# One ring of eight PSUM banks, and the first rope product kept in its bank

### Which function is being tuned?

```python
xn = layernorm(x)                       # x: 2 x 1024 x 512, float32
q, k = rope(xn @ wq), rope(xn @ wk)     # 32 query heads, 8 key/value heads of 128
v = xn @ wv
s = softmax(mask(q @ k.T / sqrt(128))) @ v @ wo   # key at most 127 places back
g = silu(bitlinear(int8_quant(up * relu(gate) ** 2), w_down))
    # gate, up = bitlinear(int4_quant(xn), w_gate / w_up), 1376 wide, ternary weights
out = x + s * g
```

### What was edited?

- All eight banks form one ring. Which bank each product takes is planned in the program from two tables: how long the product takes on TensorE (`TAKES`), and how long afterwards its bank stays held (`HELD`). A product takes the bank that the plan has back first.
- Scores, transposes of probabilities, values, output and the first transposes of x claim their banks from that ring and give them back by the bank's own semaphore. Scores are released bank by bank, no longer as a pair.
- `rotate_a` writes its product into the bank that it read; `rotate` adds `rot_b` to the bank, writes `rot_a` and only then frees the bank.
- The order of instructions on each engine's program stays; `transpose_p(n + 1)` stands in front of `output(n)` as before.

```diff
-RING = (5, 6, 7)
+RING = range(8)
...
+TAKES = {"x0": 0.5, "x": 0.5, "total": 0.2, "w": 0.5, "q": 0.3, "g": 0.9, "t": 0.45, "d": 2.4, "v": 0.5, "p": 0.45, "pv": 1.4,
+         "wo": 2.75, "s": 0.7}
+HELD = {"x0": 4.0, "x": 2.5, "total": 1.0, "w": 2.0, "q": 1.5, "g": 2.5, "t": 1.5, "d": 4.0, "v": 2.0, "p": 2.5, "pv": 2.5,
+        "wo": 5.0, "s": 5.0}
+HALF = 1.4
 def ring_places():
...
     def begin(key):
-        b = min((b for b in RING if b not in opened), key=closed.get)
+        b = min((b for b in RING if b not in opened), key=back.get)
         spot[key] = (b, turns[b])
         turns[b] += 1
         opened.add(b)
-    def end(key):
-        now[0] += 1
-        closed[spot[key][0]] = now[0]
+        now[0] = max(now[0], back[b])
+
+    def end(key, takes, held):
+        now[0] += takes
+        back[spot[key][0]] = now[0] + held
         opened.discard(spot[key][0])
...
     # in the plan, per tile n (it, j):
+                piece(piece_at(it, j, 0), 6.0)
+                piece(piece_at(it, j, 1), 14.0 if j == 0 else 5.0)
...
+            elif place == "B":
+                whole(("pv", n))
+                if n + 2 < TPB * ITERS:
+                    scores(n + 2)
+            elif place == "C":
+                piece(piece_at(it, j, 2), 7.0)
+                if n + 1 < TPB * ITERS:
+                    whole(("p", n + 1))
+            else:
+                whole(("wo", n))
...
     def scores(tile, block, j):
-                wait(pe, s_merged, tile)
...
+                    key = ("s", tile, h // 2)
+                    bank = claim(key) if h % 2 == 0 else bank_of(key)
...
     def transpose_p(tile, it, j):
+                key = ("p", tile)
+                bank = claim(key)
                 pe.wait_ge(s_prob, tile + 1)
-                wait(pe, s_ptc, tile)
-                wait(pe, s_ptp, (TPB - 1) * it + max(j - 1, 0))
...
     def values(tile, it, j):
-                wait(pe, s_ohi, tile)
-                wait(pe, s_olo, tile)
+                bank = claim(key)
...
     def output(tile, it, j):
-                pe.wait_ge(s_olo, tile + 1)
-                wait(pe, s_acc, tile)
+                key = ("wo", tile)
+                bank = claim(key)
+                freed(pe, ("pv", tile))
...
     def rotate_a(block, par, c):
                 dve.wait_ge(s_swap, 2 * (r + 1))
+                dve.tensor_tensor(bank_of(key)[:, :], bank_of(key)[:, :], cos_sin[:, 0, par * BLK:(par + 1) * BLK],
+                                  ALU.mult).then_inc(s_rot_a, 1)
+
+            def rotate(block, par, c):
+                key, r, slot = ("chunk", block, c), QK * block + c, (par + c) % 2
+                dve.wait_ge(s_rot_b, r + 1)
+                dve.wait_ge(s_rot_a, r + 1)
                 wait(dve, s_qklo, r - 1)
-                dve.tensor_tensor(rot_a[:, slot, :], bank_of(key)[:, :], cos_sin[:, 0, par * BLK:(par + 1) * BLK],
-                                  ALU.mult).then_inc(free_sem(key), 1)
...
-                freed(dve, ("chunk", block, c))
-                dve.tensor_tensor(rot_a[:, slot, :], rot_a[:, slot, :], rot_b[:, slot, :], ALU.add).then_inc(s_rot, 1)
+                dve.tensor_tensor(rot_a[:, slot, :], bank_of(key)[:, :], rot_b[:, slot, :], ALU.add).then_inc(free_sem(key), 1)
...
     def merge(tile, j):
-                dve.wait_ge(s_cur, 2 * (tile + 1))
                 for b in range(2):
+                    key = ("s", tile, b)
+                    dve.wait_ge(s_cur, 2 * tile + b + 1)
...
-                    ins = dve.copy_predicated(prob[:, j % 2, 2 * b:2 * b + 2, :], mask, src)
-                ins.then_inc(s_merged, 1)
+                    dve.copy_predicated(prob[:, j % 2, 2 * b:2 * b + 2, :], mask, src).then_inc(free_sem(key), 1)
```

More of the change, by code:

```diff
@@ L144 @@
 PSUM_JOBS = ("x", "total", "w", "q", "g", "t", "d")
+TAKES = {"x0": 0.5, "x": 0.5, "total": 0.2, "w": 0.5, "q": 0.3, "g": 0.9, "t": 0.45, "d": 2.4, "v": 0.5, "p": 0.45, "pv": 1.4,
[3 more added lines that the diff above has]
+HALF = 1.4
 def ring_places():
-    spot, turns, closed, opened, now = {}, {b: 0 for b in RING}, {b: -1 - b for b in RING}, set(), [0]
+    spot, turns, back, opened, now = {}, {b: 0 for b in RING}, {b: 0.0 for b in RING}, set(), [0.0]
     def begin(key):
-        b = min((b for b in RING if b not in opened), key=closed.get)
+        b = min((b for b in RING if b not in opened), key=back.get)
         spot[key] = (b, turns[b])
@@ L163, in whole, with piece, chunk, scores @@
         begin(key)
-        end(key)
-    def piece(p):
+        end(key, TAKES[key[0]], HELD[key[0]])
+    def piece(p, held):
         if p is not None:
[L168 to L172, removed]
+            key = ("chunk", p[1], p[3])
+            if p[4] == 0:
+                begin(key)
+                now[0] += HALF
+            else:
+                end(key, HALF, held)
+    def chunk(block, c):
+        for half in range(2):
+            piece((0, block, block, c, half), 3.0)
+    def scores(tile):
+        for b in range(2):
+            whole(("s", tile, b))
+    for t in range(TPB):
+        if t in (TPK, TPK + 2):
+            chunk(0, (t - TPK) // 2)
+        whole(("x0", t))
+    for c in range(2, NCH):
+        chunk(0, c)
+    chunk(1, 0)
+    scores(0)
     whole(("v", 0))
-    whole(("chunk", 1, 1))
+    scores(1)
+    chunk(1, 1)
+    whole(("p", 0))
     for n in range(TPB * ITERS):
@@ L289, in build_kernel @@
     s_row = [sem(f"s_row{t}") for t in range(TPK)]
-    s_bn, s_var, s_root, s_xn, s_xtr, s_xhi, s_xlo = (
-        sem(n) for n in ("s_bn", "s_var", "s_root", "s_xn", "s_xtr", "s_xhi", "s_xlo"))
+    s_bn, s_var, s_root, s_xn, s_xhi = (sem(n) for n in ("s_bn", "s_var", "s_root", "s_xn", "s_xhi"))
     s_xt, s_abs, s_vq, s_qz, s_q4 = (sem(n) for n in ("s_xt", "s_abs", "s_vq", "s_qz", "s_q4"))
@@ L330, in free_sem, with scored @@
         return s_freed[SPOT[key][0]]
+    def scored(eng, tile):
+        filled(eng, ("s", tile, 1))
     def heads(t):
@@ L411, in store_s @@
             def store_s(j):
-                sp.wait_ge(s_acc, TPB * (KV_HEADS - 1) + j + 1)
+                freed(sp, ("wo", TPB * (KV_HEADS - 1) + j))
                 sp.dma_start(s_dram[rows_of(j), :], acc[:, j, :]).then_inc(s_store[j], 16)
@@ L505, in _ @@
                 if it == 0 and j == 0:
-                    sp.wait_ge(s_xtr, TPB)
+                    filled(sp, ("x0", TPB - 1))
                     load_xt(0)
@@ L575, in project @@
                     wait(pe, s_wlo, OWN * it + c + 1)
-                    if c == 0 and batch == 0:
-                        pe.wait_ge(s_xlo, TPK * (par + 1))
+                    if c == 0 and it == 0:
+                        for t in range(par * TPK, (par + 1) * TPK):
+                            freed(pe, ("x0", t))
                     elif c == 0 and it == KV_HEADS:
@@ L607, in scores @@
                         wait(pe, s_qklo, QK * (block + 1))
-                    dst = bank_s[h // 2][:, (h % 2) * 2 * P + 2 * P - n:(h % 2) * 2 * P + 2 * P]
+                    key = ("s", tile, h // 2)
+                    bank = claim(key) if h % 2 == 0 else bank_of(key)
+                    dst = bank[:, (h % 2) * 2 * P + 2 * P - n:(h % 2) * 2 * P + 2 * P]
                     for i, (q, k) in enumerate(((q_hi, k_hi), (q_hi, k_lo), (q_lo, k_hi))):
                         ins = pe.matmul(dst, q_tile(q, h, par, t), k[:, keys], start=(i == 0), stop=(i == 2))
-                ins.then_inc(s_scores, 1)
+                    if h % 2 == 1:
+                        complete(ins, key)
             def transpose_p(tile, it, j):
+                key = ("p", tile)
+                bank = claim(key)
                 pe.wait_ge(s_prob, tile + 1)
-                wait(pe, s_ptc, tile)
-                wait(pe, s_ptp, (TPB - 1) * it + max(j - 1, 0))
                 for h in range(GROUP):
-                    ins = pe.transpose(bank_pt[:, h * P:(h + 1) * P], prob[:, j % 2, h, :], ident)
-                ins.then_inc(s_ptr, 1)
+                    ins = pe.transpose(bank[:, h * P:(h + 1) * P], prob[:, j % 2, h, :], ident)
+                complete(ins, key)
             def values(tile, it, j):
-                block = 2 * it + j // TPK
+                block, key = 2 * it + j // TPK, ("pv", tile)
                 freed(pe, ("v", block))
-                wait(pe, s_ohi, tile)
-                wait(pe, s_olo, tile)
+                bank = claim(key)
                 for before in range(min(j, 1) + 1):
@@ L630, in values @@
                     else:
-                        wait(pe, s_ppl, (TPB - 1) * it + j)
+                        pe.wait_ge(s_ppl, (TPB - 1) * it + j)
                     hi, lo = (a[:, before, :, :].rearrange("p h n -> p (h n)") for a in (pt_hi, pt_lo))
                     for i, (a, b) in enumerate(((v_hi, hi), (v_lo, hi), (v_hi, lo))):
-                        ins = pe.matmul(bank_pv[:, :], a[:, j - before, :], b, start=(before == 0 and i == 0),
```

(112 more changed lines are left out.)

20 lines of the change are left out of this document (5 added, 15 removed).

### Where does the old version spend its time?

How to read it: one execution, slowest core, us unless ns; L and a number is a source line. 1 busy time by engine, 2 the same in 40 slices (tenths; PEclk the granted TensorE clock), 3 DMA queues, 4 the chain that set the end, 5 groups by cost and what they waited for, 6 DMA issues and landing times.

```text
span 1606.9 us, 24744 instructions
## 1 busy us (share of the span) xinstructions
PE 1511.5 (94%) x7736; PEld 1200.2 (75%) x7736; DVE 1203.7 (75%) x2064; ACT 1027.3 (64%) x2635; POOL 922.2 (57%) x770
## 2 busy tenths in 40 slices
PE   6899999999999999998889999999999999999997
PEld 5677777777778787776777777777777777777775
DVE  6777777777777777786677787777877876778786
ACT  4666766667676767666666666656666665566653
POOL 4555555555555555556465664657555666576666
PEclk9899999999999999998999999999999999999998
DMA  6011202122120212014222110111110111101132
GB/s 203 20 44 43 76 27 64 55 63 63 43 73 25 83 43 68 27 49 141 69 91 71 33 43 24 37 37 30 37 43 27 59 35 53 46 24 50 44 125 79
DMA packets 87745, 91.13 MB, mean 57 GB/s; under 512 B 6016, under 2 KB 62208, under 8 KB 87488
## 3 DMA queue, kind: packets, MB, share of 16 engines
q1 hardware_dynamic: 87616, 89.54, 17.7%
HBM read 79.04 MB, written 10.49 MB: 56 GB/s over the span
## 4 chain that ended last, share of the span: by engine, by line
PE 34%; DVE 25%; ACT 17%; issue 16%; POOL 6%; DMA 1%; DVEq 0%; ACTq 0%; SPq 0%; POOLq 0%
PE bank L585 11%; PE bank L648 8%; DVE rot_a L1017 5%; ACT prob L830 4%; PE bank L634 4%; PE bank L610 4%; DVE prob L1030 3%; PE bank L680 3%; DVE pt L1271 3%; DVE wo_lo L1306 2%; DVE rot_a L1010 2%; ACT rot_b L772 2%; POOL q_lo L1348 2%; ACT pt_hi L952 2%; ACT rot_b L771 2%
## 5 line engine op out<-in xcount | busy, mean ns | idle before, releaser
L585 PE MATMUL bank<-xn_hi,w_hi 128*128 128x512 f32 x768 | 319.3, 416 | 11.1 <-DVE w_gu L1156 3.1
L585 PE MATMUL bank<-xn_hi,w_lo 128*128 128x512 f32 x768 | 303.2, 395 | 0.0
L585 PE MATMUL bank<-xn_lo,w_hi 128*128 128x512 f32 x768 | 303.0, 395 | 0.0
L1357 POOL TENSOR_TENSOR prob<-prob,rinv 128x512 f32<-128x512 f32 x128 | 133.5, 1043 | 279.0 <-DVE rinv L1039 278.4
L1348 POOL TENSOR_TENSOR q_lo<-rot_a,q_hi 128x512 fp32r<-128x512 f32 x128 | 166.1, 1297 | 206.3 <-ACT q_hi L786 206.3
L1335 POOL TENSOR_TENSOR rot_b<-rot_b,cos_sin 128x512 f32<-128x512 f32 x160 | 218.2, 1364 | 27.0 <-ACT rot_b L772 26.8
L648 PE MATMUL bank<-wo_hi,o_hi 128*128 128x512 f32 x512 | 217.3, 424 | 11.2 <-DVE o_lo L1131 5.3
L952 ACT ACTIVATE pt_hi<-pt 128x512 fp32r<-128x512 f32 x128 | 81.0, 633 | 222.3 <-DVE pt L1271 220.2
L1010 DVE TENSOR_TENSOR rot_a<-bank,cos_sin 128x512 f32<-128x512 f32 x160 | 110.0, 687 | 147.8 <-ACT rot_b L772 146.2
L648 PE MATMUL bank<-wo_hi,o_lo 128*128 128x512 f32 x512 | 202.3, 395 | 0.0
L648 PE MATMUL bank<-wo_lo,o_hi 128*128 128x512 f32 x512 | 201.8, 394 | 0.0
(11 more groups left out here) (125 smaller groups left out, 3425.9 us busy)
## 6 DMA issues: line engine op xcount, KB each, us to landing
raw<-in_L_attn_wq_dram SPq DMA_DIRECT2D x64, 256.0 KB, 2.9
raw<-in_L_attn_wo_dram SPq DMA_DIRECT2D x64, 256.0 KB, 2.8
raw<-in_L_attn_wk_dram SPq DMA_DIRECT2D x16, 256.0 KB, 2.9
raw<-in_L_attn_wv_dram SPq DMA_DIRECT2D x16, 256.0 KB, 2.9
xt<-in_L_attn_x_dram SPq DMA_DIRECT2D x16, 256.0 KB, 3.4
x_rows<-in_L_attn_x_dram SPq DMA_DIRECT2D x3, 1024.0 KB, 8.0
raw<-in_L_ffn_w_gate_dram SPq DMA_DIRECT2D x5, 512.0 KB, 3.9
raw<-in_L_ffn_w_up_dram SPq DMA_DIRECT2D x5, 512.0 KB, 4.1
```

What stands on the lines that cost most here:

```text
L585: ins = pe.matmul(bank[:, :], w[:, c, k, :], xs[:, k, cols], start=(k == 0 and i == 0), stop=(k == KT - 1 and i == 2))
L1357: pool.tensor_tensor(cur, cur, over_keys(rinv[:, j % 2, :]), ALU.mult).then_inc(s_prob, 1)
```

### How long did it take before?

| | |
|---|---|
| time of the profiled execution | 1608.7 us |
| its span in the profile | 1606.9 us |
| granted TensorE clock, mean | 0.987 |
| TensorE busy (matmuls) | 1511.5 us, 94% |
| VectorE busy | 1203.7 us, 75% |
| ScalarE busy | 1027.3 us, 64% |
| GpSimd busy | 922.2 us, 57% |

### What was expected?

TensorE was taken to bound the kernel, busy 1511.5 of 1606.9 us. Shorter waits of 20 us in all, less 4 us of new bank waits, gave net 16 us: 1588 us, 1572 to 1604 in 8 of 10 cases.

### Did it help?

The edit saved 3.7% of the run time.

The changed kernel takes 1547.16 us (median of 4 runs, 1546.19 to 1548.65) against 1605.62 us for the kernel before on the same chip (4 runs, 1604.45 to 1609.56): ratio 0.9633, 95% interval 0.9613 to 0.9652, faster. The time lies 25 us under the lower end of the range that was given (1572 us).

The account below looks back on a forecast made before the run.

Parts of the forecast that it names:

- VectorE's saving: Second rope step (L1017): with the product left in PSUM, 0.40 us times 160, 64 us less VectorE work.
- the feared surcharge: First rope step: extra cost of writing its product into PSUM, which no row showed; no separate size given.
- The strongest contrary case: PSUM writing and longer holding: 0.2 us bank waits in most of 128 tiles, 25 us; 1620 us; slower given 0.14.
- half of the `pt_lo` wait (12 us), a third of the `q_lo` wait (5 us): TensorE's waits for VectorE's `pt_lo` (25.1 us) and GpSimd's `q_lo` (14.2 us): 12 and 5 us gained.
- 3 us of ring and merge waits: TensorE's waits for banks of the ring of three and for the merge of scores: 3 us gained.
- about 95 us of time without matmuls is all that fewer waits can give: Whole kernel: TensorE busy 1511.5 of 1606.9 us, so fewer waits can gain at most about 95 us.
- 4 us of new waits for banks: TensorE, all claims from one ring and the chunk's bank held through the second rope step: 4 us lost.
- GpSimd should lose less too: GpSimd beside the second rope step: it too should lose less time to contention with VectorE; no size given.

### Why was the prediction wrong?

The main cause of the 58 us: the second rope step no longer reads two SBUF tiles, so GpSimd's instructions beside it no longer stretch it from 0.68 to as much as 1.80 us just in front of the scores and values that TensorE waits for. With the ring of eight banks and the old rope the kernel takes 1586.5 us, with the rope's product kept in its bank 1547.2 us: 39 of the 58 us. The ring by itself gives about 20 us, most of it (15.7 us) where feed-forward jobs waited for a bank of the old ring of three.

- **Right: the direction, and the size of VectorE's saving.** Forecast were 0.40 us times 160 = 64 us less on VectorE by contention with GpSimd; measured were 64.8 us (1087 to 682 ns a step). Writing the product into PSUM costs 697 ns where SBUF took 687 ns, so the feared surcharge is 10 ns. The strongest contrary case, 25 us of new waits for banks that the rope holds longer, did not come: 0.6 us of the changed kernel's waits end with the rope's release.

- **Wrong, and the step that failed: what VectorE's saving is worth to TensorE, "half of the `pt_lo` wait (12 us), a third of the `q_lo` wait (5 us)", 17 us in all. It was worth 39 us.** By the wait lists the first share was about right, 10.4 us (25.1 to 14.7); the second was not: the `q_lo` wait went whole, from 14.2 to 0.5 us. The shares rested on the mean surplus of 0.40 us, and the single steps did not enter. They came in two kinds: 82 of 160 at 0.67 to 0.72 us, and 73 over 0.9 us, 46 of them over 1.7 us. From the second to the last block of the first batch entry the last query head, on which the scores wait, was at 1.76 to 1.77 us each time, 1.09 us above the free time, and in every other block from the third on the two heads before it were as slow. Keeping only that last head's product in its bank, 32 of 160 chunks, took 20 us off the ring alone; these 32 steps held 42% of the surplus and gave 51% of the time. And adding 0.38 us of VectorE work evenly to every chunk of the changed kernel, 61.1 us in all, cost only 10 us (1557.3 us). What counts is how long the steps in front of the wait are, not the sum.

- **Wrong: "3 us of ring and merge waits".** The prediction spoke of "single waits of 1.9 to 3.1 us"; the rows are groups (3.1 us are three waits, 2.9 us two), and further small groups stood below them. The waits of the kernel before that end with the release of a bank, or with the merge of the scores, sum to 18 us by its wait list, and to 1.8 us with the ring alone, which took 20 us off by itself. In the later stretch of the kernel, with the feed-forward jobs, the same matmuls took 680.1 us before and 664.4 us with the ring alone.

- **Incomplete: that about 95 us of time without matmuls is all that fewer waits can give.** The span fell by 62.5 us, TensorE's idle time by only 34.8 us, so 27.7 us came from outside that sum. The granted clock is a part of it: 44 us of the span were at half clock before and 19 us after, by an estimate at most (44 - 19) / 2 = 12.5 us, if a matmul takes twice as long there. The rest is not the clock: in two long stretches between the same matmuls (633 us of the first batch entry and 680 us with feed-forward jobs, before), at full clock but for 3.4 us, these were busy 10.9 and 7.0 us less. The likeliest reading is waits that the profile's modelled ends of matmuls cover: within the scores, the times from start to start of matmuls fell by 17.4 us in sum, where the list's `q_lo` wait fell by 13.7 us; in front of the values by 17.0 us against 10.4 us. The Trainium skill says in "Perfetto Trace Analysis", section "Identifying the Most-Contended Engine", that matmul busy time is not a good measure of how close a kernel is to the roofline, because pipelined instructions look smaller in the trace. This trace agrees that busy time is a poor measure, by those 10.9 and 7.0 us; it does not test the reason.

- **Too large, of little weight: 4 us of new waits for banks.** Only 0.6 us end with the rope's release of a bank. Other waits grew instead: `o_lo` from 5.3 to 9.0 us, `prob` from 1.0 to 4.2 us, the start (`x_rows`) from 13.6 to 16.6 us, 10 us in all.

- **Right in kind, of no weight: "GpSimd should lose less too".** Before, in ten places the rope step began first and GpSimd's subtraction during it: five for the low weights took 1.53 us and five `pt_lo` 1.74 us in the mean, against 1.29 us with the product in its bank. That is 3.4 us in all, and GpSimd's busy time as a whole did not change (922.2 and 922.1 us).

The contention itself: before, the 76 second steps with no GpSimd arithmetic beside them took 0.68 us in the mean, the 84 others 1.45 us, and the length follows the overlap (correlation 0.95, worked out from the trace). After, 88 steps had GpSimd beside them and none took over 0.70 us. Cutting one of GpSimd's subtractions to an eighth shortened the old step from 1081 to 917 ns without a change to VectorE. In all 73 steps over 0.9 us the GpSimd instruction had begun first, and 71 of them ended 0.54 to 0.56 us after it, however long before they had begun; in one in the last chunk of a block, 218.80 against 218.24 us after the start. The Trainium skill states the mechanism in "SBUF — State Buffer", section "Who interferes with whom": a VectorE instruction with two SBUF inputs contends with a GpSimd instruction that reads SBUF, because its second input comes through a read interface that the two share; the shared ports are an exclusive lock, and the order of issue decides who blocks. The traces agree, with these 71 steps, and with the ten places where GpSimd came second and took longer.

What stays open: how much of the ring's 20 us comes from eight banks and how much from the planned order, and whether the rope in its bank can do without the larger ring. The 39 us are measured on top of the ring only.

### What carries over to other kernels?

Before a mean is used in a sum, look at the single instructions of its group, above all those that stand right in front of a wait of the engine that sets the time: a mean of 1087 ns was made mostly of 0.68 and 1.77 us here, and the long ones were on the path. Where VectorE adds two tiles while GpSimd works in SBUF, leaving one of the two in PSUM keeps the addition at its free length, at the price of a bank that is held longer. Here a ring of all eight banks paid that price (0.6 us of waits); a smaller one was not measured. Many waits of a few tenths of a us on the same kind of resource deserve their sum, and comparing starts of the same matmuls in two traces shows what the wait list misses.

### What was not expected of the hardware?

- VectorE writing a 128x512 float32 result back into the bank that it reads took 697 ns, against 687 ns into SBUF.
- A VectorE addition of two SBUF tiles that began while a GpSimd instruction ran ended 0.54 to 0.56 us after that instruction in 71 of the 73 steps over 0.9 us, whether it had begun 0.05 or 1.1 us into it. Where VectorE began first, GpSimd was the one to wait (1.74 us instead of 1.29 us for its `pt_lo`).
- Shortening GpSimd's subtractions for the low weights to 64 of 512 columns (84 of 96 instructions, which then took 0.32 us instead of 1.29 us, and 30 of 32 for `wo`) made the changed kernel 24 us faster, 1523.3 us, although TensorE waited only 0.2 us for their results before. VectorE's `wo_lo`, which also reads two SBUF tiles, fell from 1490 to 882 ns with it. An engine that nobody seems to wait for still cost 24 us; which part of that is contention stays open.
- The mean granted clock of TensorE differs between runs of one kernel: 0.987 to 0.994 in the 15 runs of the kernel before whose clock is on record, 0.994 to 0.996 in the four of the changed kernel. Before, the run at 0.994 took 1606.7 us and the one at 0.987 took 1608.7 us, so the clock has little to do with the 58 us.
